# Last two query tiles of a cross-attention projected from three bf16 parts, four context tiles later, and the context loads reordered

## The edit

The queries of m = 2 and 3 are formed from three bf16 parts of the weight and three of the centred tokens. ScalarE writes two of the weight's parts, VectorE subtracts them and writes the third; the token parts are the upper halves of the words of three f32 tiles, as `upper` reads them. All this is issued at context tiles 4 and 5. TensorE does the projection behind tile 7 and `absorbed(1)` behind tile 9. Two context loads are issued ahead of the loads of `wq_sb` for m = 2 and 3 and of the second half of `wkt_sb`.

```diff
-LATE_QUERIES = 3
-LATE_ABSORBED = 5
+LATE_SPLIT = 4
+LATE_QUERIES = 7
+LATE_ABSORBED = 9
...
+        wq_parts = place("wq_parts", [P, PARTS, MPH, KT, P], BF16)
...
-        cen0 = place("cen0", [P, KT, TP])
+        cen0_parts = place("cen0_parts", [P, PARTS, KT, TP])
+        cen0 = cen0_parts[:, 0, :, :]
... SyncE
             for i in range(3):
                 context_t(i)
+            context_t(3)
             query_weights(2)
             query_weights(3)
-            context_t(3)
+            context_t(4)
             key_weights(1)
-            for i in range(4, len(CT_LOADS)):
-                context_t(i)
+            context_t(5)
... TensorE
+            def late_queries(m):
+                for part in range(PARTS):
+                    o = ps[:, Q_BANKS[m], HC + 8 + part * TQ:HC + 8 + PARTS * TQ]
+                    for kt in range(KT):
+                        last = pe.matmul(o, wq_parts[:, part, m - MPH, kt, :], upper(cen0_parts[:, 0:PARTS - part, kt, 0:TQ]),
+                                         start=part == 0 and kt == 0, stop=part == PARTS - 1 and kt == KT - 1)
+                last.then_inc(S["q_mm"], 1)
...
                 if t == LATE_QUERIES:
+                    pe.wait_ge(S["cen0_split"], 1)
+                    pe.wait_ge(S["wq_low"], 2)
                     for m in range(MPH, KT):
-                        queries(m)
+                        late_queries(m)
... ScalarE
+            def query_weight_part(part):
+                if part == 0:
+                    for m in range(MPH, KT):
+                        act.wait_ge(in_wq[m], 16)
+                else:
+                    act.wait_ge(S["wq_low"], 1)
+                act.activation(wq_parts[:, part, :, :, :], wq_sb[:, MPH:KT, :, :], ACT.Copy).then_inc(S["wq_high"], 1)
...
                 scores(0, t)
+                if t in (LATE_SPLIT, LATE_SPLIT + 1):
+                    query_weight_part(t - LATE_SPLIT)
... VectorE
+            def late_columns(m):
+                dve.wait_ge(S["q_mm"], m + 1)
+                link(dve.tensor_reduce(q_raw[:, m, :], ps[:, Q_BANKS[m], HC + 8:HC + 8 + PARTS * TQ].rearrange("p (c t) -> p t c", c=PARTS),
+                                       AX_X, ALU.add))
+                link(dve.tensor_tensor(q_raw[:, m, :], q_raw[:, m, :], std0[:, 3, :], ALU.mult))
+                dve.scalar_tensor_tensor(q_blk[:, m, :, :], ...).then_inc(S["q_set"], 1)
...
                 if t in CT_AT:
                     context_t_low(CT_AT.index(t) + 1)
+                if t == LATE_SPLIT:
+                    link(dve.tensor_tensor(cen0_parts[:, 1, :, 0:TQ], cen0[:, :, 0:TQ], upper(cen0[:, :, 0:TQ]), ALU.subtract))
+                    dve.tensor_tensor(cen0_parts[:, 2, :, 0:TQ], cen0_parts[:, 1, :, 0:TQ], upper(cen0_parts[:, 1, :, 0:TQ]),
+                                      ALU.subtract).then_inc(S["cen0_split"], 1)
+                    dve.wait_ge(S["wq_high"], 1)
+                    late = wq_sb[:, MPH:KT, :, :]
+                    dve.tensor_tensor(late, late, wq_parts[:, 0, :, :, :], ALU.subtract).then_inc(S["wq_low"], 1)
+                if t == LATE_SPLIT + 1:
+                    dve.wait_ge(S["wq_high"], 2)
+                    dve.tensor_tensor(wq_parts[:, 2, :, :, :], late, wq_parts[:, 1, :, :, :], ALU.subtract).then_inc(S["wq_low"], 1)
                 if t == LATE_QUERIES:
                     for m in range(MPH, KT):
-                        query_columns(m)
+                        late_columns(m)
```

More of the change, by code:

```diff
@@ L213, in perceiver @@
         S = {n: sem(n) for n in (
-            "in_x in_cols in_const in_bv eps_set avg_set ones_set pad_set dve_chain act_chain mix_set bk_set "
+            "in_x cen0_split wq_high wq_low in_cols in_const in_bv eps_set avg_set ones_set pad_set dve_chain act_chain mix_set bk_set "
             "res_set mean_mm cen_set sq_set var_set var_mm std_set q_mm q_set qp_mm qp_hi_set qp_lo_set c_mm "
@@ L969, in query_columns @@
                                          over(head_of[:, :], TQ), ALU.add, ALU.mult).then_inc(S["q_set"], 1)
+            def late_columns(m):
[3 more added lines that the diff above has]
+                link(dve.tensor_tensor(q_raw[:, m, :], q_raw[:, m, :], std0[:, 3, :], ALU.mult))
+                dve.scalar_tensor_tensor(q_blk[:, m, :, :], tiles_over(q_raw[:, m, :], HPT), colt[:, BQ, m:m + 1],
+                                         over(head_of[:, :], TQ), ALU.add, ALU.mult).then_inc(S["q_set"], 1)
             for m in range(MPH):
```

## What the kernel has to compute

```python
x = x + cross_attention(layernorm(x), ctx)      # 16 heads of 32, ctx is 2048 x 512
x = x + head_mixing(layernorm(x))               # the L0_attn weights
x = x + channel_mix(layernorm(x))               # the L0_ffn weights

def cross_attention(q, ctx):
    qh = q @ Wq + bq                            # the change is in this product
    kh, vh = ctx @ Wk + bk, ctx @ Wv + bv
    p = softmax(qh @ kh.T / sqrt(32))           # for each head
    return (p @ vh) @ Wo + bo
```

## The kernel as it stood

| what | value |
|---|---|
| time, median of 3 | 153.76 us |
| the profiled execution: its own time, its span | 153.86 us, 152.1 us (core 1, the slowest) |
| spans of the eight cores | 150.8 to 152.1 us |
| granted TensorE clock, mean of a core | 0.997 to 1.000 of full speed |
| TensorE busy | 143.0 us, 94% of the span |
| VectorE busy, ScalarE busy | 118.0 us (78%), 81.2 us (53%) |
| chain that ended last | TensorE 76%, VectorE 10%, DMA 5%, ScalarE 4% |
| longest waits of TensorE, 5 to 70 us | 0.9 us for `wkt_sb`, 0.9 us in two waits for `ct_lo`, 0.3 us for `dg` |

### Its profile

The page is one execution under the profiler, slowest core; times in us unless marked ns, Lnnn a source line. Parts: engine busy times, 40 slices in busy tenths (PEclk is TensorE's granted clock), DMA queues, the critical chain, the costliest instruction groups (busy, mean ns, idle before and its releaser), DMA issues.

```text
span 152.1 us, 3100 instructions; the slowest of 8 cores (150.8 to 152.1 us)
## 1 busy us (share of the span) xinstructions
PE 143.0 (94%) x1276; PEld 138.4 (91%) x1276; DVE 118.0 (78%) x220; ACT 81.2 (53%) x139; POOL 12.4 (8%) x33
## 2 busy tenths in 40 slices
PE   7979899998999999999999999999999899988990
PEld 7978899998998999999999999999999799855990
DVE  0446483879699999797499989999889669759882
ACT  3256445776687478731775692625662424655400
POOL 4100000000000000030000020247000100300000
PEclk9999999999999999999999999999999999999999
DMA  7799999996000000029999500351716000000000
GB/s 99 216 341 310 335 340 345 332 360 231 2 2 4 0 0 0 4 73 291 260 314 304 211 0 4 101 175 28 252 34 241 0 6 0 4 0 0 0 4 18
DMA packets 4333, 19.93 MB, mean 131 GB/s; under 512 B 864, under 2 KB 992, under 8 KB 2400
## 3 DMA queue, kind: packets, MB, share of 16 engines
q1 hardware_dynamic: 4176, 19.73, 41.7%
q10 hardware_dynamic: 144, 0.01, 0.1%
HBM read 19.68 MB, written 0.07 MB: 130 GB/s over the span
## 4 chain that ended last, share of the span: by engine, by line
PE 76%; DVE 10%; DMA 5%; ACT 4%; issue 2%; SPq 1%; DVEq 0%
PE ps L440 10%; PE ps L434 10%; PE ps L435 10%; PE ps L400 9%; PE ps L404 9%; PE ps L396 8%; DMA wkt_sb<-in_wkt 5%; PE ps L324 4%; PE ps L372 3%; PE ps L476 3%; PE ps L513 2%; DVE cr_lo L897 2%; DVE ct_lo L891 2%; PE ps L348 1%; ACT cr_hi L685 1%
## 5 line engine op out<-in xcount | busy, mean ns | idle before, releaser
L434 PE MATMUL ps<-p_hi,cr_hi 128*128 128x264 f32 x120 | 30.9, 289 | 0.0
L435 PE MATMUL ps<-p_hi,cr_lo 128*128 128x264 f32 x120 | 30.4, 284 | 0.0
L435 PEld LDWEIGHTS ps<-p_hi,cr_lo 128*128 128x128 f32 x120 | 22.7, 189 | 0.0
L434 PEld LDWEIGHTS ps<-p_hi,cr_hi 128*128 128x128 f32 x120 | 22.6, 188 | 0.0
L400 PE MATMUL ps<-qp_hi,ct_lo 128*128 128x264 f32 x128 | 21.1, 287 | 0.9 <-DVE ct_lo L891 0.9
L396 PE MATMUL ps<-qp_hi,ct_hi 128*128 128x264 f32 x128 | 21.7, 290 | 0.1
L404 PE MATMUL ps<-qp_lo,ct_hi 128*128 128x264 f32 x128 | 20.7, 284 | 0.0
L696 ACT ACTIVATE sc<-ps 128x264 f32<-128x264 f32 x32 | 12.5, 390 | 15.0 <-PE ps L404 14.4
L440 PE MATMUL ps<-p_lo,cr_hi 128*128 128x264 f32 x120 | 19.5, 285 | 0.0
L400 PEld LDWEIGHTS ps<-qp_hi,ct_lo 128*128 128x128 f32 x128 | 17.6, 188 | 1.4 <-DVE ct_lo L891 1.4
L396 PEld LDWEIGHTS ps<-qp_hi,ct_hi 128*128 128x128 f32 x128 | 17.7, 188 | 0.6 <-issue 0.2
(11 more groups left out here) (203 smaller groups left out, 235.4 us busy)
## 6 DMA issues: line engine op xcount, KB each, us to landing
cr_raw<-in_ctx_r SPq DMA_DIRECT2D x4, 1024.0 KB, 24.2
ct_raw<-in_ctx_t SPq DMA_DIRECT2D x3, 1024.0 KB, 14.8
wq_sb<-in_wq SPq DMA_DIRECT2D x4, 256.0 KB, 6.7
wkt_sb<-in_wkt SPq DMA_DIRECT2D x2, 512.0 KB, 10.0
w_q_sb<-in_w_q SPq DMA_DIRECT2D x1, 1024.0 KB, 6.1
w_k_sb<-in_w_k SPq DMA_DIRECT2D x1, 1024.0 KB, 9.8
wv_sb<-in_wv SPq DMA_DIRECT2D x1, 1024.0 KB, 12.9
wo_sb<-in_wo SPq DMA_DIRECT2D x1, 1024.0 KB, 16.1
```

Source lines behind the costliest of these rows:

```text
L434: pe.matmul(o, cr_hi[:, t, d], hi, start=t == 0, stop=False)
L435: pe.matmul(o, cr_lo[:, t, d], hi, start=False, stop=False)
```

## Timing with the edit

Change in run time: +0.74%.

| | before | after |
|---|---|---|
| median (range), 5 runs each on the same chip | 154.01 us (153.4 to 154.29) | 155.06 us (154.79 to 155.7) |
| ratio | | 1.0074, 95% interval 1.0052 to 1.0096 |
| slowest profiled core: span | 152.1 us | 153.3 us |
| spans of the eight cores | 150.8 to 152.1 us | 151.8 to 153.3 us |
| the stretch from tile 2's low product (the first tile is 0) to the first matmul of the spread maxima (L420, now L423), all eight cores | 31.62 to 31.67 us | 32.76 to 32.80 us |

The kernel became slower by 0.74%, 1.14 us of 154.01. All of it lies in one stretch of the first phase, which is the same on every core within 0.05 us: 32.79 - 31.64 = 1.15 us.

A forecast was written before the change was run, and what follows sets the result against it. The prediction took TensorE as nearly dense where the change acts, with everything later following it. Its terms, -0.85 + 0.9 + 0.45 + 0.3 = +0.8 us, gave 154.5 us, between 153.5 and 155.2.

The forecast's parts named there:

- The order of the loads: Loads reordered behind the first three context tiles: they release no earlier wait of TensorE, so their order gives nothing by itself.
- The saving on TensorE: Late queries: 24 bf16 matmuls take about 0.9 us in place of 1.76 us of f32, 0.85 us off the chain.
- The relay: Weight parts made serially by ScalarE and VectorE from tile 4, done at 25.5 us; TensorE waits 0.9 us after tile 7.
- Tile 8's low product: VectorE's maximum and low part of tiles 8 and 9 ready at about 27.4 us, wanted at 27.0: 0.45 us more.
- Absorbing behind tile 9: Moves ScalarE's three evictions in front of the parts of tile 12, which was already late: 0.3 us added.
- The strongest way to the other side: Context tiles land earlier, VectorE and ScalarE run ahead, no later waits: 152.9 us; faster by over 0.5% given 0.12.

## Review

### Why the prediction was right, and which term was too small

The main cause of the loss is the splitting of the weight in turns between two engines. The late queries need the weight in three bf16 parts. ScalarE copies, VectorE subtracts, ScalarE copies the rest, VectorE subtracts again; with these four steps left out the stretch in question fell from 32.79 to 31.15 us, below the 31.64 us of the kernel before. The stretch runs from the low product of context tile 2 (the first is 0) to the spread maxima; each value is for a full clock, on most of the eight cores, the first and last row on one chip and the others on another:

| what the kernel has | stretch | step |
|---|---|---|
| before | 31.64 us | |
| and the new order of loads | 31.64 us | 0.00 |
| and queries behind tile 7, absorbing behind tile 9, still f32 | 31.98 us | +0.34 |
| and bf16 products, but no weight split | 31.15 us | -0.83 |
| and the weight split: the whole change | 32.79 us | +1.64 |

The sum is +1.15 us; the measured ratio of 1.0074 on 154.01 us is +1.14 us.

- The order of the loads was predicted to give nothing. With that order alone the stretch stayed at 31.62 to 31.65 us on six cores. On two it took 31.78 and 31.90 us, as the absorbing behind tile 5 was late there, on one of them by a 0.2 us wait for the weights that the new order loads later; the changed kernel absorbs four tiles later, after they have landed.
- The saving on TensorE was predicted at 0.85 us, from twenty-four bf16 matmuls that take about 0.9 us together in place of 1.76 us of f32 ones. It held: 0.83 us. The queries took 0.90 us.
- The relay, these four steps, was predicted to end at 25.5 us and to make TensorE wait 0.9 us for the queries' weights. VectorE's last difference did run from 24.27 to 25.50 us. This is the mis-sized term: the loss was 1.20 us. The forecast measured from 24.6 us, the modelled end of tile 7, but the next product could have started at 24.44 us, as a product starts 0.49 us behind the one before while each is counted busy for 0.65 us; and the queries started 0.14 us after the difference was done.
- Tile 8's low product was predicted 0.45 us late, since VectorE has a maximum and a context part left. Tile 8 lost 0.41 us: 1.48 us from its high product to its third one, and 1.07 us with the four steps left out.
- Absorbing behind tile 9 was predicted to add 0.3 us at tile 12, by putting ScalarE's evictions ahead of that tile's parts. The place, tested with f32 queries, added 0.34 us, 0.30 us of it at tile 12: its high product started 0.22 us later against the product before it, and its low product another 0.08 us. The prediction left out VectorE's own share there. In the changed kernel it subtracts the absorbed queries' high part and takes a maximum until 34.11 us, as late as ScalarE ends the high part that VectorE needs next (34.09 us).
- The strongest way to the other side was that the context tiles land earlier, both engines run ahead and no wait appears. The tiles did land earlier, and the low part of tiles 4 and 5 was begun 1.7 us earlier (16.54 instead of 18.23 us), but the relay can't use that: its first step stands behind tile 4's scores in ScalarE's program, and these wait for TensorE.

The forecast was 154.5 us and slower by 0.8 us; it came out 1.14 us slower. The mechanism is the one forecast, and one wait was 0.3 us short. Most of the rest of the way to 155.06 us is the base: the kernel before had a median of 153.76 us in the three runs that the forecast started from, and of 154.01 us in the five set beside the change.

Moving the queries one tile on made it worse: ratio 1.0141 instead of 1.0074, on another chip, whose granted clock was low in part of the stretch. Cutting the turns and keeping the four operations gave 0.9997 (0.997 to 1.0025) there. On that chip's cores 0 to 3, all at the same clock, the stretch took 32.2 to 32.3 us without the four steps, 32.4 to 32.5 us with them but without the turns, and 34.5 us with the turns and the queries one tile on. So it isn't chiefly the 2.1 us of ScalarE and 2.5 us of VectorE work that cost, but the time of both engines spent waiting for each other, 1.07 and 1.12 us, with context tiles queued behind. What the run without turns would save with a full clock in the stretch wasn't measured. An earlier start of the relay, or narrower pieces of it, wasn't tried. The Trainium skill, Perfetto Trace Analysis, section Optimizing Scalar/DVE Operations, says of engines that cause bubbles on others without being saturated that "breaking up instructions may allow work to be completed sooner"; no run here shows it.

### What to carry to other kernels

When work is taken off the busiest engine by preparing operands on two others, lay out the preparation as a timeline with its turns, not as a sum of busy times: here 0.83 us saved cost 1.64 us. Then look at what is queued behind it on those engines, as a wait holds up every tile that follows in that engine's program: with the queries one tile later, ScalarE took a tile's scores at 26.55 us, behind a copy that it had waited 1.01 us for, though TensorE had ended the tile at 24.83 us. Where the starts of the cores scatter by more than the effect, take the stretch between two fixed instructions of the trace, on all cores: before and after the change it agreed within 0.05 us, and with the four steps left out within 0.06 us, where the times of whole runs of that last kernel only gave 1.0014 (0.9954 to 1.0074). It holds for one granted clock; where that differed between cores, so did the stretch (33.2 and 32.6 us in one execution).

### What the runs showed of the hardware

On one of the chips the granted clock was lower in the middle of this very stretch. Busy time, granted clock and share of DMA in windows, first the run without turns on that chip (core 2), then the changed kernel on the first:

```profile
14.00:22.00 8.00, 7.49 (x60) 1.00 0.96 330
24.00:36.00 12.00, 12.00 (x104) 0.81 1.01 338
38.00:48.00 10.00, 10.00 (x85) 0.99 0.01 3
```

```profile
24.00:36.00 12.00, 10.76 (x101) 1.00 1.01 336
```

The clock fell at about 23 us, where the spacing of the products went from 0.49 to 0.54 us, and was back at 0.99 from 38 us on with TensorE busy throughout. The granted clock of 0.81 is neither full speed (2.4 GHz) nor the lower level (1.2 GHz). A context tile took 1.62 us there instead of 1.46 us, 11% more and not 23%, so at full clock something beside the clock holds these matmuls. The Trainium skill, TensorE: Matmul & The Clock Gate, section Seeing it yourself, tells of a limiter that takes a whole die to 13/16 of the clock (0.81) when three or more of its cores run dense matmuls. The value agrees. The condition doesn't decide it here, and the measurement stands against it: the clock came back while the matmuls went on, and the traces of these kernels on the other two occasions, just as dense on all eight cores, read 1.00, even from 62 to 110 us. Nor was it always one value for a die: in the run with the queries one tile later, cores 4 and 5 read 0.94 from 24 to 34 us and cores 6 and 7 read 0.75.

The kernel before took 156.73 us on that chip and 154.01 us on the first, a difference of more than twice the effect under study. The f32 kernel in the new place took 0.9% more than the kernel before on that chip, where with a full clock the stretch lost only 0.34 us; why the two differ by more at the lower clock stays open, as the kernel before has no trace there.
